# A first attention in a new order and by halves, and a second mixture combined by halves

### Which function is being tuned?

```python
# block 0: attention with softmax over the head dimension (16 heads of 8)
q = softmax(heads(LN(x) @ Wq.T + bq)); k = softmax(heads(y @ Wk.T + bk)); v = heads(y @ Wv.T + bv)
kv = einsum('bhnd,bhne->bhde', k, v); D_inv = 1 / sum(q * sum(k, axis=-2))
x = x + (q + einsum('bhnd,bhde->bhne', q, kv) * D_inv) @ Wp.T + bp
# block 0: feed-forward part, weights rounded to -1, 0, 1 times a scale
#   scale = clip(mean(|w|, axis=1), 1e-5); tern = clip(round(w / scale), -1, 1)
#   _bitlinear(x, w) = x @ ((w + (tern - w)) * scale).T
x = x + bitlinear(relu(bitlinear(LN(x), w_fc) + gate * (LN(x) @ v.T @ fast_b.T @ u.T)) ** 2, w_proj)
# block 1: one-headed attention with a mask; top-2 mixture of 8
w = softmax(where(mask == 0, -inf, (LN(x) @ Wq.T) @ (y @ Wk.T).T / sqrt(128)))
x = x + w @ (y @ Wv.T); x = x + top2_mixture(x)
# block 2: 16-headed attention; slot mixture of 16 experts x 64 slots
x = x + attention(LN(x), y)
logits = einsum('bnd,esd->bnes', LN(x), LN(slot_embeds) * scale)
dispatch = softmax(logits, axis=1); combine = softmax(logits.reshape(b, n, -1))
slots = einsum('bnd,bnes->besd', x_normed, dispatch)
x = x + combine @ ((gelu(slots @ Wg + bg) * (slots @ Wu + bu)) @ Wd + bd)
# block 3: 16-headed attention; nearest centroid picks one of 8 experts
x = x + attention(LN(x), y); x = x + expert[argmin(dist2(rms(x), centroids))](rms(x))
```

### Which lines change?

In `a1` the bias rows of the first attention come by a small load of their own and are put into PSUM by a product with ones, ahead of the projections; the softmax steps read PSUM. The multiplication of q by the inverse sum moves to GpSimd, the eviction of v to ScalarE, and the addition of q to the numerators becomes two accumulating products with the identity. The weight's subtraction and addition around the ternary values are left out, the two weight matrices are compared one after the other, and everything from the numerators on goes by halves of two sequences. The slot normalisation, keys of `a3` and the splitting of weights for `m1` change places. In `m2` the combining products of three of the eight slot groups go ahead of the last down-products, and the rest go half by half. In `m3` the last chunk, the last addition and the store go by halves, and the first scaled copy comes first.

```diff
# TensorE, a1
+                pe.wait_ge(*ready("one"))
+                warm_ones(16)
+                pe.wait_ge(loaded["first"], 16)
+                for k, row, n in ((3, BK0, S2), (0, BV0, S2), (2, BQ0, N)):
+                    warm_ones(3)
+                    mm(bank(k, 0, T, n), ONE[0:1, 0:n], FIRST[:, D * row:D * row + D].unsqueeze(1).to_broadcast([1, NB, D]),
+                       start=True, stop=False)
+                warm_ones(8)
                 pe.wait_ge(loaded["ct"], 16)
                 pe.wait_ge(loaded["early"], 16)
...
-                warm_up(2, 5)
...
+                warm_ones(6)
+                after("exp")
+                inc(flip(2, QK[:, 0]), "qt_ps")
...
-                warm_up(1, 6)
...
+                for b in range(NB):
+                    mm(half4((2, 6)[b // 2])[:, b % 2, :], QK[:, 0, b, :], IDN, start=(b % 2 == 0), stop=False)
...
+                for h in range(2):
+                    after("o", h + 3)
+                    for b in (2 * h, 2 * h + 1):
+                        last = mm(half4((2, 6)[h])[:, b % 2, :], OO[:, b, :], IDN, start=False, stop=(b % 2 == 1))
+                    inc(last, "ot_ps")
...
                 pe.wait_ge(*ready("betas"))
                 pe.wait_ge(loaded["w1"], 16)
+                pe.wait_ge(*ready("scales_pj"))
                 beta_rows(0)
...
+                pe.wait_ge(loaded["select"], 16)
+                pe.wait_ge(*ready("k2l"))
+                pe.wait_ge(*ready("bda"))
+                keys("a2", 0)
...
                 pe.wait_ge(*ready("wpj"))
-                for b in range(NB):
+                for h in range(2):
                     for c in range(4):
-                        last = mm(bank(1, 128 * b, 128 * b + 128), R2[:, c, 128 * b:128 * b + 128], WPJ[:, c, :],
-                                  start=(c == 0), stop=(c == 3))
-                inc(last, "dn_ps")
+                        after("sq", max(c, h) + 1)
+                        for b in (2 * h, 2 * h + 1):
+                            last = mm(half4(1 + h)[:, b % 2, :], R2[:, c, 128 * b:128 * b + 128], WPJ[:, c, :],
+                                      start=(c == 0 and b % 2 == 0), stop=(c == 3 and b % 2 == 1))
+                    inc(last, "dn_ps")
...
# vector engine, a1
-                dve.tensor_tensor(kq, bank4(3, 128, S2), BC[0:S2, BK0, :].unsqueeze(1).to_broadcast([S2, NB, D]),
-                                  ALU.add).then_inc(sem["a1_k"], 1)
...
-                dve.tensor_tensor(VV[0:S2, :, 0:D], bank4(0, 128, S2), BC[0:S2, BV0, :].unsqueeze(1).to_broadcast([S2, NB, D]),
-                                  ALU.add).then_inc(sem["a1_vv"], 1)
...
-                dve.tensor_tensor(q, bank4(2), BC[:, BQ0, :].unsqueeze(1).to_broadcast([128, NB, D]), ALU.add).then_inc(sem["a1_q"], 1)
...
-                dve.tensor_tensor(qheads, qheads, QKR[:, 0:64].unsqueeze(2).to_broadcast([128, 64, HD]),
-                                  ALU.mult).then_inc(sem["a1_qk"], 1)
...
-                w = RAW[:, 0:2 * F0].rearrange("p (a f) -> p a f", a=2)
-                dve.tensor_tensor(ABS, w, HALF, ALU.is_gt)
-                dve.scalar_tensor_tensor(HALF, w, -1.0, HALF, ALU.mult, ALU.is_gt).then_inc(by("compared"), 1)
+                step(compare(0))
...
-                dve.tensor_tensor(OO[:, :, :], OO[:, :, :], QK[:, 0, :, :], ALU.add).then_inc(sem["a1_o"], 1)
+                half = HALF[:, 0, :]
                 step(dve.tensor_tensor(ABS[:, 0, :], ABS[:, 0, :], half, ALU.subtract))
-                step(dve.tensor_tensor(ABS[:, 0, :], ABS[:, 0, :], w, ALU.subtract))
-                step(dve.tensor_tensor(ABS[:, 0, :], ABS[:, 0, :], w, ALU.add))
                 step(dve.tensor_tensor(ABS[:, 0, :], ABS[:, 0, :], SCL[0], ALU.mult))
...
                 norm(v, "a1", 1, x)
+                dve.wait_ge(*ready("half_pj"))
+                compare(1).then_inc(by("compared"), 1)
...
# GpSimd, a1: the new order
+            rstd(a1, "a1", 1)
+            half, scale = HALF[:, 1, :], SCL[1]
             pool.wait_ge(*ready("compared"))
             step(pool.tensor_tensor(half, ABS[:, 1, :], half, ALU.subtract))
-            step(pool.tensor_tensor(half, half, w, ALU.subtract))
-            step(pool.tensor_tensor(half, half, w, ALU.add))
             pool.tensor_tensor(WPJ[:, :, :].rearrange("p c d -> p (c d)"), half, scale, ALU.mult).then_inc(by("wpj"), 1)
...
+            gain(0)
+            rstd(a1, "a1", 2)
             pool.wait_ge(*ready("slot_mv"))
...
-            rstd(a1, "a1", 2)
...
-            gain(0)
-            pool.wait_ge(*ready("v3"))
-            split("a3", V32[0:S2])
...
# TensorE, m2
+                def combine(k, h):
+                    after("es", k + 1)
+                    after("ctt", k + 1)
+                    for b in (2 * h, 2 * h + 1):
                         at = (D + 1) * (b % 2)
+                        last = mm(bank(2 + h, at, at + D + 1), CTT[:, k, b, :], ES[:, k, b, :],
                                   start=(k == 0 and b % 2 == 0), stop=(k == 7 and b % 2 == 1))
+                    return last
                 down(6)
-                down(7)
-                after("even", 4)
-                for k in range(8):
+                after("even", 5)
+                for k in range(3):
+                    combine(k, 0)
+                    combine(k, 1)
+                down(7)
+                for h in range(2):
+                    for k in range(3, 8):
+                        last = combine(k, h)
+                    last.then_inc(sem["m2_cm_ps"], 1)
# all engines, m3
+        def part3(n):
+            if n < N3 - 2:
+                return n, slice(0, T)
+            return N3 - 2, slice(T // 2 * (n - N3 + 2), T // 2 * (n - N3 + 3))
...
                 add(E3 - 2)
-                add(E3 - 1)
+                add(E3 - 1, 0)
+                add(E3 - 1, 1)
# loads and stores
+            sp.dma_start(FIRST[:, :], t["rows"][0:1, 0:3 * D]).then_inc(loaded["first"], 16)
             load("x", X[:, :, :])
             load("early", EAR[:, :])
+            n = MID["o2"][0] + D
+            sp.dma_start(RAW[:, 0:n], t["mid"][:, 0:n]).then_inc(loaded["mid"], 16)
+            load("tiny", TIN[0:R0, :])
             load("rows", ROW[:, :])
-            load("tiny", TIN[0:R0, :])
-            load("mid", RAW)
...
-            sp.wait_ge(sem["m3_acc"], E3)
-            sp.dma_start(out, X[:, :, :]).then_inc(sem["m3_stored"], 16)
-            sp.wait_ge(sem["m3_stored"], 16)
+            for h in range(2):
+                sp.wait_ge(sem["m3_acc"], E3 + h)
+                sp.dma_start(out[:, 2 * h:2 * h + 2, :], X[:, 2 * h:2 * h + 2, :]).then_inc(sem["m3_stored"], 16)
+            sp.wait_ge(sem["m3_stored"], 32)
```

More of the change, by code:

```diff
@@ L405, in _ @@
             pool.memset(EXPO[:, :], -0.5)
-            pool.memset(ONE[:, :], 1.0)
+            pool.memset(ONE[:, :], 1.0).then_inc(by("one"), 1)
             pool.memset(ONB[:, :], 1.0)
@@ L1003, in a1 @@
-                step(dve.tensor_tensor(ABS[:, 0, :], ABS[:, 0, :], w, ALU.add))
                 step(dve.tensor_tensor(ABS[:, 0, :], ABS[:, 0, :], SCL[0], ALU.mult))
                 dve.wait_ge(*ready("low_ps"))
+                dve.wait_ge(loaded["rows"], 16)
                 dve.scalar_tensor_tensor(WFC[:, :], bank(7), GATE, ABS[:, 0, :], ALU.mult, ALU.add).then_inc(by("wfc"), 1)
+                after("xb")
+                for h in range(2):
+                    after("proj_ps", h + 1)
+                    dve.tensor_tensor(x[:, 2 * h:2 * h + 2, :], half4((3, 2)[h]), x[:, 2 * h:2 * h + 2, :], ALU.add).then_inc(sem["a1_x"], 1)
@@ new lines, in a1 @@
+                dve.wait_ge(loaded["slots"], 16)
+                for k in range(4):
+                    dve.bn_stats(SST[:, k, :], SE[:, k, :])
+                for h in range(2):
+                    after("dn_ps", h + 1)
+                    dve.tensor_tensor(x[:, 2 * h:2 * h + 2, :], half4(1 + h), x[:, 2 * h:2 * h + 2, :], ALU.add).then_inc(sem["a1_x"], 1)
+                    after("x", h + 3)
+                    for b in (2 * h, 2 * h + 1):
+                        last = dve.bn_stats(AST[:, b, :], x[:, b, :])
+                    if h == 0:
+                        for k in range(4, 8):
+                            other = dve.bn_stats(SST[:, k, :], SE[:, k, :])
+                        other.then_inc(by("slot_stats"), 1)
@@ L1020, in a1 @@
+                last.then_inc(sem["a1_mv"], 1)
+                stats(v, "a1", 2, x, begun=True)
                 dve.wait_ge(*ready("slot_stats"))
@@ L1404, in _ @@
             m2()
-            attention("a3", "m2_done")
+            attention("a3", None)
             m3()
@@ L1522, in a1 @@
                     inc(last, "num_ps")
+                for h in range(2):
+                    after("o", h + 3)
+                    for b in (2 * h, 2 * h + 1):
+                        last = mm(half4((2, 6)[h])[:, b % 2, :], OO[:, b, :], IDN, start=False, stop=(b % 2 == 1))
```

(66 more changed lines are left out.)

455 lines of the change are left out of this document (235 added, 220 removed).

### What did one profiled run look like?

The page is one execution under the profiler, slowest core; times in us unless marked ns, Lnnn a source line. Parts: engine busy times, 40 slices in busy tenths (PEclk is TensorE's granted clock), DMA queues, the critical chain, the costliest instruction groups (busy, mean ns, idle before and its releaser), DMA issues.

```text
span 335.3 us, 6803 instructions; the slowest of 8 cores (331.1 to 335.3 us)
## 1 busy us (share of the span) xinstructions
PE 280.1 (84%) x2685; PEld 198.6 (59%) x2685; DVE 217.0 (65%) x553; ACT 180.7 (54%) x377; POOL 126.9 (38%) x130
## 2 busy tenths in 40 slices
PE   1785598679999998988978789799798678899993
PEld 1652255336888885535665457688694467556662
DVE  3599854484777666455563765957705765668995
ACT  2230232725988883336733997666832579046551
POOL 3236194072000002025803540849902086225563
PEclk9998589999999999879858999999999955599999
DMA  7995000060156540000000000000000000000000
GB/s 154 294 325 204 1 0 1 2 231 21 27 226 244 202 183 0 2 0 2 3 3 0 0 0 2 3 2 2 3 2 0 2 2 3 2 0 1 2 2 31
DMA packets 3366, 18.30 MB, mean 55 GB/s; under 512 B 639, under 2 KB 895, under 8 KB 1799
## 3 DMA queue, kind: packets, MB, share of 16 engines
q1 hardware_dynamic: 3191, 17.63, 16.2%
q10 hardware_dynamic: 144, 0.25, 0.2%
HBM read 17.61 MB, written 0.26 MB: 53 GB/s over the span
## 4 chain that ended last, share of the span: by engine, by line
PE 56%; DVE 19%; ACT 11%; POOL 5%; issue 4%; DMA 3%; SPq 0%; DVEq 0%; ACTq 0%; POOLq 0%
PE PS L1811 9%; PE PS L1883 3%; ACT MA L761 3%; DMA ROW<-in_rows 3%; DVE MA L1116 2%; PE PS L1433 2%; PE PS L1959 2%; PE PS L1942 2%; PE PS L1804 2%; PE PS L1955 2%; PE PS L1956 2%; PE PS L1800 2%; PE PS L1801 2%; POOL MA L469 2%; PE PS L1437 2%
## 5 line engine op out<-in xcount | busy, mean ns | idle before, releaser
L403 POOL TENSOR_TENSOR ARS<-AVE,EXPO 128x4 f32<-128x4 f32 x8 | 8.5, 1062 | 78.1 <-DVE AVE L890 78.1
L499 POOL TENSOR_TENSOR MA<-MA 120x1024 f16<-120x1024 f32 x12 | 26.2, 2186 | 29.8 <-ACT MA L702 29.7
L1811 PEld LDWEIGHTS PS<-W,MA 128*128 128x128 f32 x256 | 33.0, 192 | 4.0
L1811 PE MATMUL PS<-W,MA 128*128 128x128 f32 x256 | 33.1, 275 | 0.0
L532 POOL TENSOR_TENSOR W<-W 128x256 f16<-128x256 f32 x32 | 23.2, 739 | 15.1 <-ACT W L795 15.0
L725 ACT ACTIVATE MA<-PS,B1P 128x512 f32<-128x512 f32 x32 | 21.9, 684 | 10.5 <-PE PS L1811 7.1
L1116 DVE TENSOR_REDUCE MA<-PS 128x4 f32<-128x480 f32 x32 | 19.5, 652 | 10.4 <-PE PS L1666 10.4
L565 ACT ACTIVATE ANT<-PS 128x256 f32<-128x256 f32 (+2 forms) x15 | 6.4, 426 | 34.1 <-PE PS L1623 17.0
L554 POOL TENSOR_TENSOR MA<-MA 128x512 f16<-128x512 f32 x16 | 18.5, 1158 | 16.4 <-ACT MA L847 16.4
L1433 PE MATMUL PS<-SELX 128*128 128x512 f16 x74 | 21.5, 427 | 1.3 <-ACT SET L652 1.3
L696 ACT ACTIVATE MA<-PS 120x1024 f32<-120x1024 f32 x16 | 16.4, 1024 | 7.5 <-PE PS L1700 7.2
(11 more groups left out here) (364 smaller groups left out, 862.9 us busy)
## 6 DMA issues: line engine op xcount, KB each, us to landing
AA<-in_split SPq DMA_DIRECT2D x9, 1024.0 KB, 4.6
W<-in_w SPq DMA_DIRECT2D x2, 2048.0 KB, 20.5
MA<-in_mid SPq DMA_DIRECT2D x1, 1216.0 KB, 12.5
SELX<-in_select SPq DMA_DIRECT2D x1, 512.0 KB, 18.0
ROW<-in_rows SPq DMA_DIRECT2D x1, 449.0 KB, 8.5
EAR<-in_early SPq DMA_DIRECT2D x1, 384.0 KB, 5.9
X<-in_x SPq DMA_DIRECT2D x1, 256.0 KB, 3.4
LAT<-in_late SPq DMA_DIRECT2D x1, 256.0 KB, 17.7
```

The costliest lines, as they stand in the source:

```text
L499: pool.tensor_tensor(ETL[u % 3][0:S2], ET[u % 2][0:S2], ETH[u % 3][0:S2], ALU.subtract).then_inc(sem["at_etl"], 1)
L1811: last = mm(bank((4, 0)[(e - 1) % 2], N * b, N * b + N), HID[:, c, N * b:N * b + N], W2[:, e - 1, c, :], start=(c == 0 and b == 0), stop=( ...
```

### How fast was the old version?

| what | before |
|---|---|
| time, median of 3 runs | 336.67 us (336.4 to 338.5) |
| the profiled execution's own time | 337.05 us |
| its span on the slowest core (331.1 to 335.3 over the cores) | 335.3 us |
| TensorE busy | 280.1 us (84%) |
| vector engine busy | 217.0 us (65%) |
| ScalarE busy | 180.7 us (54%) |
| GpSimd busy | 126.9 us (38%) |
| TensorE, vector engine, ScalarE in the chain that ended last | 56%, 19%, 11% |

### What was expected?

The first 69 us were taken as bound by one chain mostly on the vector engine, not TensorE; 12 us there, 2.4 us in the second mixture and about 2.5 us in the last sum to about 17 us: 319.5 us, range 313 to 327.

### Did it help?

Run time went down by 3.5%.

The changed kernel takes 0.9654 of the time before (95% interval 0.9613 to 0.9694): on the 336.67 us of before that is 325.0 us, 11.7 us less.

A forecast was written before the change was run, and what follows sets the result against it.

The forecast's parts named there:

- the first stage's term: First 69 us: one chain, mostly on the vector engine, shortened at four places; 12 us remain after 1 us is taken off.
- The first attention: First stage: bias rows and bias additions give about 4 us, fewer tensor operations and a later weight comparison about 5 us.
- the wait for the bias rows: First attention: bias rows no longer hold the first key sum back by 2.25 us, part of about 4 us.
- The three operations that vanish: First attention: numerators' addition (1.68 us) and weights' subtraction and re-addition (one 1.67 us) go, part of about 5 us.
- The feed-forward part: Hidden products (5.88 us) ran at half clock; a kept clock gives back some 2.5 us, half counted for removed warm-ups.
- deduction of 1 us: First stage: taken off because GpSimd's weight scaling precedes the layer norm's power and first-mixture weights must land earlier.
- The second attention: First stage: 6.22 us slot normalisation goes behind the last layer norm's power, last softmax by halves; about 2.5 us.
- worst case: TensorE at half clock for another 30 us (about 15 us) while the first mixture waits for postponed work: 341 us.
- The second mixture: Three eighths of 6.91 us combining products fill the down-products' wait, about half gained; residual halves about 1 us: 2.4 us.
- the last one: Last mixture: final hidden chunk and 1.13 us addition by halves, first store hidden, head reordered; about 2.5 us.
- The way to slower: TensorE, started earlier with fewer warm-ups, falls to half clock in another 30 us stretch, costing about 15 us; slower 0.03.

### Why was the prediction right, and where its sum was wrong?

The forecast was 319.5 us with a range of 313 to 327 us, faster; measured were 325.0 us (0.9654 of the time before). Direction and range held. The sum promised 17 us and 11.7 us came. The main cause of the measured outcome is the first stage's shorter chain: with the new first stage alone the kernel took 0.9808 of the time before, 6.5 us less, and with only the two later mixtures changed it took about 3.8 us less (334.6 against 338.4 us). Both mechanisms that the forecast named are real; the failing step is the first stage's term, 12 us forecast and 6.5 us measured. That the time still fell into the range is in part luck: a gain of 3.8 us that the sum did not have stands against losses that it did not have either.

- **The first attention, forecast about 9 us: 5.5 us measured** at the first residual sum on the slowest core (35.59 us before, 30.11 us after; 2.8 to 6.5 us over the eight cores). The three operations that vanish did vanish. But the forecast took the wait for the bias rows as gained, 2.25 us, and looked no further at what would hold the keys next. That is TensorE, in its own order: the new warm-up products with ones and the products that bring the bias ran from 1.02 to 11.68 us, and the first key operation came at 13.43 us instead of 10.20 us.
- **Those products are not simply a loss.** With the products with ones removed, and the bias products of q and v behind the key products, the key maximum came at 9.27 us, and yet the kernel was 4.1 us slower than the changed one (0.9775 of the time before): the products up to about 23 us took nearly twice their time (2.08 us instead of 1.16 us for the same eight), and the first residual sum came 2.4 us later on the median core. The two parts of that edit were not run apart. The Trainium skill says in "TensorE: Matmul & The Clock Gate", part 1, that the clock is throttled by default and that activity releases it; these two runs agree on five cores, while on three cores of the changed kernel the bias products took 2.06 us each up to 12.7 us, although TensorE had worked without a pause from 1.02 us on, and only later ones ran at the upper level.
- **The feed-forward part, forecast to be even or slightly better: 3.2 us longer on the slowest core** (20.07 us instead of 16.85 us between the residual sums; between 0.2 us less and 3.2 us more over the cores), although the hidden products fell from 5.88 to 3.70 us as hoped. A wait of order took that gain back: ScalarE stood at the third attention's keys until 41.74 us, while the first hidden product was done about 4 us earlier. With the rectifications of the hidden products put first, this part took 14.07 us instead of 17.03 us where the clock stayed at 1.00. The rest is the clock. On the four cores where it stayed up this part took 17.0 us, much as before (15.9 to 17.5 us); on the other four it took 18.7 to 20.6 us. On the slowest core the products that gather the mixture's bias, which stand ahead of the transposes, took 3.40 us instead of 1.92 us (clock 0.50 from 32 to 34 us, 0.68 from 34 to 36 us), and the down-products 5.96 us instead of 4.42 us (0.50 from 46 to 48 us). The forecast's deduction of 1 us was for GpSimd's scaling and for weights that must have landed, not for either of these.
- **The second attention, forecast 2.5 us: 6.1 us measured** (16.97 us before, 10.89 us after, between the residual sums). The forecast credited the halves and the later slot normalisation. 3.8 us of it are the third attention's keys and values, which no longer stand between the softmax and its last product: put back there, this way was 3.8 us longer on the cores that kept their clock. The sum did not have this term. The 2.3 us that stay with them put back are close to the 2.5 us that were credited.
- **The first mixture's head, not in the sum: 2.2 us lost** on all eight cores (24.21 us instead of 22.01 us to its first addition). The work moved out of the second attention now stands ahead of the mixture's first products. Moving only its warm-up and the wait for the slots away gave back 1.0 us of it, and the keys put back also 1.0 us; the two were not tried together. The forecast named this danger only for its worst case.
- **The second mixture, forecast 2.4 us, and the last one, 2.5 us: 3.8 us together.** By the residual's writes on the slowest core of the whole change 1.2 us came in the second, 0.6 us in the attention behind it, 1.7 us in the last and 0.3 us behind its last addition. In the second, the forecast had the early combining products fill a wait of the last down-products. They filled none: they started at 236.35 us, when GpSimd had just delivered what the down-products need (236.26 us), took 2.92 us and held these back. What came is a shorter wait of TensorE ahead of them, 1.09 us instead of 2.22 us, where one of GpSimd's additions (1.28 us) had gone to the vector engine, and the residual's update by halves.
- **The way to slower did not come.** In the profiled run of the changed kernel no new stretch of 30 us fell to half clock: 260 to 290 us, in the third attention, reads 0.60 on the slowest core and read 0.61 before the change.

Not settled: between 0.2 and 1.2 us of the mixture's head, as the two remedies of 1.0 us each may overlap, and the 1.4 us by which the whole change (11.7 us) exceeds its two parts alone (10.3 us). The latter lies within the intervals. The attention behind the first mixture, which the change does not touch, takes 42.0 to 45.7 us by core before and 42.0 to 44.4 us after, and in the profiled run with the new first stage alone the second mixture took 81.1 to 81.2 us on three cores, the slowest among them, and 78.2 to 78.6 us on the others; such a difference can come from either place.

### What carries over to other kernels?

When a wait is removed, look in each engine's program order for what stands ahead of the same operation next; here TensorE's new products held the first key operation until 13.43 us, later than the wait that was removed, and ScalarE's order held the rectifications back by about 4 us. Work taken off a chain must be priced where it lands: 3.8 us won in one stage cost 1.0 us at the head of the next. And warm-up products on the chain of waits may still pay; take them out and measure before calling them waste (here 4.1 us slower without them).

### What did the runs show of the hardware that was not expected?

The granted clock in the windows starts at 1.00 on every core, and until its first change that reading can be wrong: on one core of the changed kernel it reads 1.00 over the first 20 us, while the bias products there took 2.06 us each; on another core they took 2.07 us where the clock reads 0.50, and 1.11 us ahead of that. On the five cores where they ran fast at first the clock fell to 0.50 between 7.5 and 8.5 us, with TensorE busy without a pause; what made it fall is not shown. Which of the two a core gets varied from core to core in one execution: five cores wrote the first residual sum at 29.2 to 29.6 us and three at 32.1 to 32.2 us.

An addition or subtraction of two on-chip tensors of 128x512 values took the vector engine 1.67 to 1.75 us three times in a row in the kernel before, while GpSimd ran operations on two tensors (26.02 to 32.01 us), and 0.69 us right behind that (at 32.59 us); in the changed kernel the subtraction took 0.68 us with GpSimd at rest. The Trainium skill, in "GPSIMD Engine Reference", section "Specifications", calls GpSimd's on-chip memory interfaces shared with the vector engine, in contention with instructions that read two tensors there; the two kernels' rows agree.
